# First tokens in two transfers, mask later, last down product with stationary activations, gate product second

## The diff under test

Four edits. (1) The first tokens come as tiles 0 to 1 and 4 to 7 on SP's queue and tiles 2 to 3 on ScalarE's; one `keep_clock` matmul less; the causal mask for the row maxima is made after the first layernorm. (2) In all MLP steps but the first two, the up product of a chunk is made ahead of the gate product, the third up product's wait stands ahead of both, and the gating waits for the gate alone. (3) The last half group's down product has the activations stationary and gives tokens on partitions; VectorE then multiplies by the scale as a row, where before ScalarE scaled and TensorE transposed. (4) In the tail ScalarE centres the two last halves, and VectorE's steps are reordered.

```diff
-            for h in range(HALVES):
-                s = half_tiles[h]
-                sp.dma_start(x_sb[:, s.start:s.stop, :], xr[0, :, s.start:s.stop]).then_inc(x0_loaded[h], 16)
+            sp.dma_start(x_sb[:, 0:OT, :], xr[0, :, 0:OT]).then_inc(x0_loaded[0], 16)
+            sp.dma_start(x_sb[:, GT:NT, :], xr[0, :, GT:NT]).then_inc(x0_loaded[1], 16)
...
+            act.dma_start(x_sb[:, OT:GT, :], x.rearrange("b (t p) c -> b p t c", p=P)[0, :, OT:GT]).then_inc(
+                x0_between_loaded, 16)
...
+            sp.dma_start(s_down_row, s_down.rearrange("c o -> o c").to_broadcast([P, C])).then_inc(row_loaded, 16)
...
-            keep_clock(7)
+            keep_clock(6)
...
             def up(g, c, general, three):
                 if c == 0:
                     pe.wait_ge(xt2_ready, g + 1)
-                if c == 3 or c == 2 and not three:
+                if c >= 2:
                     pe.wait_ge(gated, KC * g + c - 1)
+                if three:
+                    product(ps_u[:, c % 2, :], [(W2, columns(c))], xt_hi, xt_lo, general)
                 product(g_bank(c, three), [(W1, columns(c))], xt_hi, xt_lo, general).then_inc(g_done, 1)
-                if c == 2 and three:
-                    pe.wait_ge(gated, KC * g + 1)
-                product(ps_u[:, c % 2, :], [(W2, columns(c))], xt_hi, xt_lo, general).then_inc(u_done, 1)
+                if not three:
+                    product(ps_u[:, c % 2, :], [(W2, columns(c))], xt_hi, xt_lo, general).then_inc(u_done, 1)
...
-            def gate_h1(g, c):
+            def gate_h1(g, c, u_last):
                 v.wait_ge(gate_ready, KC * g + c + 1)
-                v.wait_ge(u_done, KC * g + c + 1)
+                if u_last:
+                    v.wait_ge(u_done, KC * g + c + 1)
...
-            scale_last(1)
+            centre_last(0)      # ScalarE: y + (-mean), two tiles each
+            centre_last(1)
...
             lo_last_h3(1, 1)
-            last_variance(0)
+            ins = last_stats(0)
             lo_last_h3(1, 2)
+            last_variance(0, ins)
             lo_last_h3(1, 3)
-            centre_last(0)
-            add_ln(G - 2)
+            add_ln(G - 2, slice(0, HT))
+            scale_tokens()
+            last_variance(1, last_stats(1))
+            add_ln(G - 2, slice(HT, GT)).then_inc(out_ready, 1)
             add_last(0)
-            last_variance(1)
-            centre_last(1)
             add_last(1)
...
+            def last_down_tokens(general):
+                passes = [(h3_hi, w_hi), (h3_lo, w_hi)] + ([(h3_hi, w_lo)] if general else [])
+                for k in range(KC):
+                    pe.wait_ge(h3_ready if k < KC - 1 else h3_hi_ready, KC * G + k + 1)
+                    for n, (h, w) in enumerate(passes):
+                        if k == KC - 1 and n == 1:
+                            pe.wait_ge(h3_ready, KC * G + k + 1)
+                        for t in range(HT):
+                            c = (HT + t) * P
+                            ins = pe.matmul(ps_g[:, t, 0:P], h[:, k, c:c + P],
+                                            w[:, W3, columns(k)], start=(k == 0 and n == 0),
+                                            stop=(k == KC - 1 and n == len(passes) - 1))
                 ins.then_inc(y_back, 1)
...
-                last_down(1, general)
-                transpose_last(1)
+                last_down_tokens(general)
```

More of the change, by code:

```diff
@@ L109, in layer_kernel @@
         w_x = sb("w_x", [P, C + 1])
+        s_down_row = xn[2][:, 0, :]
         x_rows = nc.dram_tensor("x_rows", [P, QUADS, BANK // QUADS], F32).ap()
@@ L183, in layer_kernel @@
         x0_loaded = [sem(f"x0_loaded{h}") for h in range(HALVES)]
+        x0_between_loaded = sem("x0_between_loaded")
         x_loaded = sem("x_loaded")
+        row_loaded = sem("row_loaded")
+        minus_mean_ready = sem("minus_mean_ready")
         out_stored = sem("out_stored")
@@ L188, in layer_kernel @@
         w_vx_ready = sem("w_vx_ready")
+        mask_ready = sem("mask_ready")
         w_x_done = sem("w_x_done")
@@ L412, in _ @@
             st.then(pool.memset(ones[:], 1.0))
-            st.then(pool.memset(mask_own[:], 0.0))
-            st.then(pool.affine_select(out=mask_own[:], in_=mask_own[:], compare_op=ALU.is_ge, fill=NEG,
-                                       base=BANK - P, pattern=[[-1, BANK]], channel_multiplier=1))
             def rstd1(b, h=1, cols=slice(None)):
@@ L427, in _ @@
             pool.wait_ge(xn_dve_ready, HALVES)
+            st.then(pool.memset(mask_own[:], 0.0))
+            pool.affine_select(out=mask_own[:], in_=mask_own[:], compare_op=ALU.is_ge, fill=NEG,
+                               base=BANK - P, pattern=[[-1, BANK]], channel_multiplier=1).then_inc(mask_ready, 1)
+            pool.wait_ge(mask_ready, 1)
             pool.memset(lat_l1[0][R:R + 1, :].bitcast(F32), -0.5).then_inc(consts_ready, 1)
@@ L778, in last_h3, with scale_last @@
                 act.copy(h3_hi[:, c, half(h)], h3_full[:, c % 2, half(h)]).then_inc(h3_hi_ready, 1)
-            def scale_last(h):
-                act.wait_ge(y_done, G + h)
-                act.activation(yt[:, half(h)], ps_y[:].rearrange("p t n -> p (t n)")[:, half(h)], ACT.Copy,
+            def scale_last():
+                act.wait_ge(y_done, G)
+                act.activation(yt[:, half(0)], ps_y[:].rearrange("p t n -> p (t n)")[:, half(0)], ACT.Copy,
                                scale=s_down_col[:, 0:1]).then_inc(yt_ready, 1)
@@ L790, in _, with centre_last @@
             act.wait_ge(y_back, 1)
-            scale_last(0)
+            scale_last()
             last_h3(1, 2)
             last_h3(1, 3)
-            scale_last(1)
+            y_last = y_tok[:].rearrange("p b t j -> p (b t j)")
+            def centre_last(h):
+                act.wait_ge(minus_mean_ready, h + 1)
+                for t in range(h * HT, (h + 1) * HT):
+                    y = y_last[:, t * P:(t + 1) * P]
+                    ins = act.activation(y, ps_u[:, 0, t * P:(t + 1) * P] if h == 0 else y, ACT.Identity,
+                                         bias=ln_bias[:, t:t + 1])
+                ins.then_inc(y_ln_ready, 1)
+            centre_last(0)
+            centre_last(1)
         @block.vector
@@ L805, in ln1_stats @@
                 for t in half_tiles[half]:
+                    if b == 0 and t == OT:
+                        v.wait_ge(x0_between_loaded, 16)
                     ins = v.bn_stats(bn[:, t, :], x_sb[:, b * NT + t, :])
@@ L857, in take_max @@
                     t, k, width = max_chunks[n]
+                    if b == 0 and n == 0:
+                        v.wait_ge(mask_ready, 1)
                     v.wait_ge(max_scores_done, NMX * b + n + 1)
@@ L1056, in mlp_step @@
                          second=False, first_y=False, first_s=False, wait_x1=False):
-                gate_h1(g, 0)
-                gate_h1(g, 1)
+                gate_h1(g, 0, first or second)
+                gate_h1(g, 1, first or second)
                 if has_3:
@@ L1064, in mlp_step @@
                 lo_h1(g, 0)
-                gate_h1(g, 2)
+                gate_h1(g, 2, first or second)
                 lo_h1(g, 1)
-                gate_h1(g, 3)
+                gate_h1(g, 3, first or second)
                 if not has_3:
@@ L1181, in lo_last_h3, with last_stats, last_variance, scale_tokens @@
                                 h3_hi[:, c, half(h)].bitcast(F32), ALU.subtract).then_inc(h3_ready, 1)
-            def last_variance(h):
+            y_last = y_tok[:].rearrange("p b t j -> p (b t j)")
+            def last_stats(h):
                 v.wait_ge(y_back, h + 2)
                 for t in range(h * HT, (h + 1) * HT):
[L1186 to L1191, removed]
-                v.wait_ge(y_ln_ready, g + 1)
[L1193 to L1201, removed]
+                    ins = v.bn_stats(bn[:, t, :], ps_u[:, 0, t * P:(t + 1) * P] if h == 0 else
+                                     y_last[:, t * P:(t + 1) * P])
+                return ins
+            def last_variance(h, ins):
+                cols = slice(h * HT, (h + 1) * HT)
+                both_variance(G + 2 + h, ins, cols)
+                v.tensor_scalar(ln_bias[:, cols], ln_mean[:, cols], -1.0, None, ALU.mult).then_inc(minus_mean_ready, 1)
+            def scale_tokens():
+                v.wait_ge(row_loaded, 16)
+                v.wait_ge(y_back, HALVES + 1)
+                y_two = y_last[:, half(1)].rearrange("p (t c) -> p t c", c=C)
+                st.then(v.tensor_tensor(y_two, ps_g[:, :, 0:P],
+                                        s_down_row.unsqueeze(1).to_broadcast([P, HT, C]), ALU.mult))
+            def add_ln(g, tiles):
+                v.wait_ge(y_ln_ready, g + 1)
+                xs = x_sb[:, g * GT + tiles.start:g * GT + tiles.stop, :]
+                return v.tensor_tensor(xs, xs, y_ln[:, tiles], ALU.add)
             def add_last(h):
@@ L1220, in _ @@
             lo_last_h3(0, 3)
-            add_ln(G - 3)
```

(22 more changed lines are left out.)

## What the kernel has to compute

```python
# attention on layernorm(x); R = 64, one latent for queries and keys
latent = h @ W_basis.T
scores = latent @ latent.T / sqrt(R), causal, softmax
x = x + layernorm((att @ (h @ W_v.T + b_v)) @ W_o.T + b_o)
# MLP on layernorm(x); weights w* are -1, 0 or 1, 512 hidden features
h = silu(x @ w1.T * s1) * (x @ w2.T * s2)
h = gelu(h @ h1.T * s_h1)
h = gelu(h @ h2.T * s_h2)
x = x + layernorm(h @ w3.T * s3)
```

## The kernel as it stood

| what | value |
|---|---|
| time, median of 3 runs | 505.8 us (504.34 to 506.25) |
| the profiled execution's own time | 507.06 us |
| its span in the profile | 505.3 us |
| TensorE matmul busy | 491.4 us, 97% |
| ScalarE busy | 412.7 us, 82% |
| VectorE busy | 419.7 us, 83% |
| GpSimd busy | 143.2 us, 28% |
| 230 to 470 us: PE, ScalarE, VectorE busy | 240.0, 216.2, 203.8 us |

### Its profile

One profiled execution on the slowest core, in us unless ns is written; L12 is line 12 of the kernel. 1 busy time (PEld: TensorE's weight loads), 2 busy tenths in 40 slices (PEclk: granted clock), 3 DMA queues, 4 the chain that ended last, 5 costly groups with the idle time before them and its releaser, 6 DMA issues.

```text
span 505.3 us, 7637 instructions
## 1 busy us (share of the span) xinstructions
PE 491.4 (97%) x2220; PEld 382.4 (76%) x2220; DVE 419.7 (83%) x1228; ACT 412.7 (82%) x730; POOL 143.2 (28%) x160
## 2 busy tenths in 40 slices
PE   7899999999999999999999999999999999999994
PEld 6567666766766678888888888888888888888893
DVE  6789999999977579769789797797897987976966
ACT  4878678678656698989989889899898898998973
POOL 5354274374373102001231222212312312121121
PEclk9899999999999999999999999999999999999997
DMA  5840000000000000120220211302302112022012
GB/s 169 277 133 1 2 0 2 1 2 1 2 0 1 1 2 21 41 65 21 84 90 34 83 55 60 93 21 83 103 22 83 63 62 83 30 74 63 21 42 65
DMA packets 37354, 25.95 MB, mean 51 GB/s; under 512 B 1825, under 2 KB 32466, under 8 KB 37330
## 3 DMA queue, kind: packets, MB, share of 16 engines
q1 hardware_dynamic: 37330, 25.66, 16.1%
HBM read 14.36 MB, written 11.27 MB: 51 GB/s over the span
## 4 chain that ended last, share of the span: by engine, by line
PE 89%; DVE 4%; ACT 3%; issue 1%; POOL 1%; DMA 1%; POOLq 0%; DVEq 0%; ACTq 0%
PE ps_h L1534 44%; PE ps_yt L1326 12%; PE ps_y L1534 5%; PE ps_u L1534 5%; PE ps_g L1534 4%; PE ps_max L1283 3%; PE ps_s L1308 3%; PE ps_s L1310 3%; PE ps_prep L1258 3%; PE ps_prep L1339 2%; PE ps_prep L1253 1%; PE ps_t L1534 1%; PE ps_max L1339 1%; DVE h_full L1006 1%; DMA x_sb<-x_dram 1%
## 5 line engine op out<-in xcount | busy, mean ns | idle before, releaser
L1534 PE MATMUL ps_h<-h_hi,w_hi 128*128 128x512 f32 (+1 forms) x520 | 198.3, 384 | 0.0
L1534 PE MATMUL ps_h<-h_lo,w_hi 128*128 128x512 f32 (+1 forms) x520 | 197.9, 383 | 0.0
L1534 PEld LDWEIGHTS ps_h<-h_hi,w_hi 128*128 128x128 f32 x520 | 97.7, 188 | 19.5
L1534 PEld LDWEIGHTS ps_h<-h_lo,w_hi 128*128 128x128 f32 x520 | 97.8, 188 | 19.3
L455 POOL TENSOR_TENSOR ln_rstd<-ln_var,minus_half 128x8 f32<-128x8 f32 (+2 forms) x20 | 28.2, 1409 | 179.8 <-DVE ln_var L282 179.8
L1326 PE MATMUL ps_yt<-probs,xa 128*128 128x512 f32 (+1 forms) x192 | 76.0, 500 | 0.0
L1006 DVE SCALAR_TENSOR_TENSOR h_full<-ps_u,scales,gate 128x512 f32<-128x512 f32 x64 | 46.4, 746 | 34.9 <-ACT gate L679 34.9
L553 ACT ACTIVATE probs<-ps_s 128x512 f32<-128x512 f32 (+1 forms) x96 | 45.2, 492 | 22.6 <-PE ps_s L1310 22.0
L690 ACT ACTIVATE h_full<-ps_h,scales 128x512 f32<-128x512 f32 x64 | 44.2, 690 | 22.1 <-PE ps_h L1534 11.0
L1017 DVE TENSOR_TENSOR h_lo<-h_full,h_hi 128x512 fp32r<-128x512 f32 x64 | 46.1, 737 | 16.8 <-ACT h_hi L695 16.7
L504 POOL TENSOR_TENSOR x_sb<-x_sb,y_ln 128x512 f32 (+1 forms) x13 | 33.6, 2586 | 79.9 <-DVE y_ln L1036 79.9
(11 more groups left out here) (146 smaller groups left out, 937.5 us busy)
## 6 DMA issues: line engine op xcount, KB each, us to landing
out_dram<-x_sb SPq DMA_DIRECT2D x15, 256.0 KB, 2.3
x_sb<-x_dram SPq DMA_DIRECT2D x7, 512.0 KB, 3.7
y_rows<-y_blocks SPq DMA_DIRECT2D x14, 256.0 KB, 2.0
y_tok<-y_rows SPq DMA_DIRECT2D x14, 256.0 KB, 2.8
x_rows<-x_blocks SPq DMA_DIRECT2D x13, 256.0 KB, 2.0
xt_raw<-x_rows SPq DMA_DIRECT2D x13, 256.0 KB, 3.1
w_raw<-w_mlp_t_dram SPq DMA_DIRECT2D x1, 2816.0 KB, 12.4
x_sb<-x_dram SPq DMA_DIRECT2D x2, 256.0 KB, 3.0
```

The costliest lines, as they stand in the source:

```text
L1534: ins = pe.matmul(bank, w[:, chunk, cols], h[:, k, :], start=(k == 0 and n == 0), stop=(k == len(weights) - 1 and n == len(passes) - 1))
```

## Expected

TensorE was taken to set the time from about 16 us to 496 us. 505.8 - 0.4 (start) - 0.2 (tail) + 4.2 (loop) = 509.4 us, taken as 509.0 us for possible absorption; range 505.0 to 511.5 us.

## On the chip

New time over old: 1.0118, so slower.

| | before | after |
|---|---|---|
| time, median of 5 runs | 505.8 us (504.34 to 506.85) | 511.48 us (511.3 to 512.55) |
| ratio after / before | | 1.0118, 95% interval 1.0096 to 1.0141 |
| span of the profiled execution | 505.3 us | 510.7 us |
| step of the MLP (13 intervals) | 20.11 us | 20.57 us |

The account below looks back on a forecast made before the run.

Parts of the forecast that it names:

- the main term: MLP loop: TensorE waiting about 0.3 us a step, 4.2 us in 14 steps, added to the kernel's time.
- the size of the loss in a step: MLP loop: about 0.3 us of TensorE waiting in each of 14 steps.
- the two places that the forecast had: TensorE's waits in a step: for the first gating, about 0.12 us lost, and for the third layer's first gelu.
- the early wait: Third pair of first products: TensorE needs the first gating at once; late start and weight load lose about 0.12 us.
- The slide of ScalarE: From the third silu on, ScalarE runs 0.59 us later; first gelu of the third layer ends at 353.28, not 352.69.
- The forecast took 0.4 us off: Whole sum: 509.4 us taken as 509.0 us, as part of the slide may be absorbed.
- The start: First tiles: half the bytes bring statistics about 0.4 us sooner than 3.70 us; the layernorm chain moves up as much.
- The tail: From the down product at 497.37 to the end: 0.2 us back, ScalarE's scaling and transposes gone, a VectorE multiplication added.
- The signal saved on VectorE: MLP loop: one signal less saves nothing, as the gating waits for the gate anyway.

## Afterwards

### Why the forecast was too low, with the mechanism right

The main cause: with the up product first, the third chunk's gate product ends two matmuls later, and ScalarE's silu waits for it (0.5 us in each step). ScalarE had no idle time from there to the next layer's first gelu, so it hands that lateness to TensorE at two later waits. Besides, the third up product now stands directly behind the wait for the first gating. Together they lengthen the MLP's step from 20.11 to 20.57 us, 6.0 us over 13 intervals, of a kernel that went from 505.8 to 511.48 us. With the old order put back in the changed kernel it took 505.3 us and the step was 20.11 us; with the new order in the third chunk alone it took 511.8 us.

The forecast was 509.0 us, 3.2 us above the kernel before, with a range from 505.0 to 511.5 us. The rise measured was 5.7 us. The median of 511.48 us lies at the very edge of that range, and the measured ratio of 1.0118 on 505.8 us gives 511.8 us, past it. The direction and the path were right; the size of the main term was not.

- The step that failed is the size of the loss in a step: the forecast took about 0.3 us, as 4.2 us in 14 steps, and it measured 0.46 us, 6.0 us over 13 intervals. The forecast ended the account at the third layer. The late gelu chain meets TensorE once more, at the second layer's first chunk: 0.10 us in the step that was read, beside 0.33 us at the two places that the forecast had. With ScalarE scaling only 128 of the 512 columns of the down product, which takes 0.32 us from its chain between silu and gelu, both waits for the gelu were gone and the kernel took 507.85 us, a step of 20.27 us. So ScalarE's part is 0.30 us a step, and 0.16 us stay at the early wait. Over 13 intervals the 0.16 us missing from the forecast are 2 us.
- The early wait: the forecast had TensorE lose 0.12 us at the gating that it now needs at once. With the wait alone moved ahead of the gate product, in the old order, the step grew by 0.115 us (the kernel took 507.64 us), so the term holds by itself. In the changed kernel it is 0.19 us in the step that was read: from the start of the matmul ahead of the wait to the end of the gating it is 0.25 us (349.77 to 350.02) where it was 0.19 us before (347.40 to 347.59). With ScalarE's scaling shortened, the idle time of TensorE's weight loads at this wait falls from 4.2 to 3.7 us in 13 steps, the same as with the wait alone moved; so most of the extra is ScalarE's lateness, carried over from the step before.
- The slide of ScalarE: the forecast had all behind the third silu 0.59 us late, and TensorE waiting for the first gelu of the third layer, 0.3 us a step together with the early wait. The slide is there: the third silu starts 1.25 us behind the first matmul of its pair (350.08 to 351.33), before it was 0.68 us (347.63 to 348.31), and from the third silu to the first gelu it is 3.68 us (351.33 to 355.01), before it was 3.69 us (348.31 to 352.00). The two restarts up to there cost 0.33 us, about as forecast. ScalarE works strictly in order: the rounding of the second chunk, whose gating ended at 350.69, ran only behind the waiting silu, at 351.92. The Trainium skill, page "PSUM — Partial Sum Buffer", section "Engine vs sequencer instructions", says that ScalarE's queue is strictly first in, first out; the trace agrees.
- The forecast took 0.4 us off, from 509.4 to 509.0 us, as part of the slide might be absorbed. Nothing was absorbed; the term had no row behind it.
- The start was to give 0.4 us. The first statistics began 0.28 us sooner, at 3.42 instead of 3.70 us, and 0.17 us of it is left at the first row maximum of the attention (11.59 instead of 11.76 us).
- The tail was to give 0.2 us. It gave 0.08 us in this trace and nothing in that of the changed kernel with the loop put back (9.59 instead of 9.45 us from the third layer's last matmul to the end). The statistics of the last half came 0.60 us sooner and the last addition ended 0.44 us sooner, but 0.36 us went again behind it. The last three stores, 512 KB in all, are now issued within 1.6 us (505.85 to 507.49), where before it took 3.7 us (498.80 to 502.45); that they hold each other up was not tried by itself. With the loop put back, start and tail together moved the time from 505.95 to 505.3 us, which the interval (0.9973 to 1.0011) doesn't tell from no change.
- The signal saved on VectorE was to save nothing. Right: with all gating waits put back and the order changed in the third chunk alone, the step was the same 20.57 us.

### What to carry to other kernels

Before the order of two products is swapped, ask which engine begins with the first result and how long it then runs with no idle time: a consumer that works strictly in order and is 90% busy (216.2 of 240.0 us) passes the delay of one result on to each later wait, and all those restarts add up, so follow the chain round the whole loop and not to the first wait alone. Slack at a wait of TensorE is to be counted to the weight load's place, 0.23 us ahead of the matmul, and not to the matmul's; missing it costs the load's 0.10 to 0.11 us even where the matmul itself is not late (0.10 us here, at the second layer's first chunk). A reordering that hides nothing on the engine that sets the time, here one signal less on VectorE, has only its price.

### What the runs showed of the hardware

A restart of TensorE costs 0.10 to 0.11 us beyond the wait itself, with a weight load of 128 columns and the granted clock at 1.00. With one wait moved ahead of the gate product and nothing else of the order changed, the step grew by 0.115 us.

The granted clock in one stretch of the start differs between executions of kernels that are alike there. The changed kernel and the changed kernel with the loop put back have the same start. From 16 to 20 us (columns: stretch, its length, busy time of each engine from PE to POOL, granted clock, DMA share, GB/s), the first and the second:

```profile
16.00:20.00 4.00, 4.00 (x13) 2.76 (x12) 2.09 (x8) 2.89 (x8) 1.18 (x4) 0.57 1.08 363
...
16.00:20.00 4.00, 4.00 (x19) 2.64 (x18) 2.87 (x10) 3.59 (x11) 1.50 (x5) 1.00 1.06 382
```

The first had TensorE at the lower level, 1.2 GHz, for most of the stretch, the second at 2.4 GHz throughout. The kernel before had the lower level a little later:

```profile
18.00:22.00 4.00, 4.00 (x13) 2.31 (x11) 1.84 (x7) 3.19 (x9) 0.86 (x3) 0.57 0.88 271
```

Ahead of it TensorE had done little from 15 to 16 us: it was busy for 0.12 us in the kernel before, for 0.41 us in the changed one, and for 0.33 us where the clock did not fall, so these rows do not tell which of them loses it. The kernel with the loop put back reached the third gate product of the third MLP step at 204.9 us, the kernel before at 206.9 us. Of these 2.0 us the earlier start explains 0.3 us at most; an estimate for the clock is 4 us at 0.57, or 1.7 us. The 25 runs of the kernel before point the same way: the five with a mean granted clock of 0.997 or 0.998 took 504.25 to 504.50 us, the two at 0.990 and 0.991 took 507.74 and 507.09 us. This is why two spans of one run each are poor evidence for a gain of half a microsecond at the start, and why the step's length was read from first to last start inside the loop.
